# Final norm of three batches moved from VectorE to ScalarE, with an offset made on GpSimd

**Profile.** The page is one execution under the profiler, slowest core; times in us unless marked ns, Lnnn a source line. Parts: engine busy times, 40 slices in busy tenths (PEclk is TensorE's granted clock), DMA queues, the critical chain, the costliest instruction groups (busy, mean ns, idle before and its releaser), DMA issues.

```text
span 360.4 us, 7203 instructions
## 1 busy us (share of the span) xinstructions
PE 325.2 (90%) x2338; PEld 285.0 (79%) x2338; DVE 269.6 (75%) x893; ACT 165.4 (46%) x302; POOL 192.1 (53%) x204
## 2 busy tenths in 40 slices
PE   6969894959999999999999999999999899988980
PEld 2646553549978879999788799999999799978880
DVE  6699889697866878978787788987545788576436
ACT  1634534526554543655545446545555454554200
POOL 4064248760054553224454765846777446877852
PEclk9999897898999999999999999999999999999997
DMA  7948933342003124311111544213139312111152
GB/s 196 237 68 155 256 110 116 103 112 55 20 30 99 32 60 113 79 38 47 36 41 32 184 133 115 68 35 106 60 98 213 72 29 70 32 43 42 47 165 74
DMA packets 61246, 32.60 MB, mean 90 GB/s; under 512 B 15995, under 2 KB 58823, under 8 KB 61210
## 3 DMA queue, kind: packets, MB, share of 16 engines
q1 hardware_dynamic: 55322, 23.43, 26.8%
q0 software_dynamic: 4256, 7.94, 7.8%
q10 hardware_dynamic: 1632, 0.79, 0.8%
HBM read 19.01 MB, written 13.69 MB: 91 GB/s over the span
## 4 chain that ended last, share of the span: by engine, by line
PE 58%; DVE 15%; issue 10%; POOL 7%; DMA 6%; ACT 3%; DVEq 0%; POOLq 0%; SPq 0%; ACTq 0%
PE ps_o L795 18%; POOL slot_rows L1508 4%; DVE prod L1311 3%; PE bank L639 3%; PE bank L649 2%; PE pair0g L778 2%; PE bank L756 2%; PE bank L651 2%; PE ps_o L592 2%; PE pair1g L778 2%; PE pair0g L780 2%; PE pair0g L779 2%; PE bank L619 2%; DMA slot_in<-slot_rows 2%; PE pair0h L778 2%
## 5 line engine op out<-in xcount | busy, mean ns | idle before, releaser
L795 PE MATMUL ps_o<-proj_sb,hidden 128*104 128x128 f32 x768 | 96.4, 273 | 1.1 <-DVE o_sb L1323 1.0
L1508 POOL DMA_INDIRECT slot_rows<-x_rows,row_to x64 | 72.0, 1125 | 42.7 <-DVE prod L1311 24.8
L795 PEld LDWEIGHTS ps_o<-proj_sb,hidden 128*104 128x104 f32 x768 | 90.0, 170 | 2.7 <-ACT hidden L991 1.3
L1560 POOL DMA_INDIRECT picked<-expert_rows,row_from x48 | 50.1, 1045 | 35.3 <-DVE prod L1311 22.7
L984 ACT ACTIVATE gate_s<-pair0g,bgate_sb 128x308 f32<-128x308 f32 x64 | 33.1, 517 | 72.7 <-PE pair0g L780 71.2
L1311 DVE SCALAR_TENSOR_TENSOR prod<-pair1h,bfc_sb,gate_s 128x308 f32<-128x308 f32 x64 | 34.2, 535 | 22.7 <-ACT gate_s L984 22.5
L991 ACT ACTIVATE hidden<-prod 128x616 f32<-128x616 f32 x64 | 45.5, 711 | 9.5 <-DVE prod L1311 9.5
L1311 DVE SCALAR_TENSOR_TENSOR prod<-pair0h,bfc_sb,gate_s 128x308 f32<-128x308 f32 x64 | 34.2, 534 | 14.7 <-ACT gate_s L984 13.8
L1484 POOL TENSOR_TENSOR rstd<-shifted,power 128x4 f32<-128x4 f32 x24 | 25.2, 1055 | 37.1 <-DVE shifted L1080 36.8
L984 ACT ACTIVATE gate_s<-pair1g,bgate_sb 128x308 f32<-128x308 f32 x64 | 32.9, 515 | 24.2 <-PE pair1g L780 23.7
L778 PE MATMUL pair1g<-slotT_hi,gate_hi 128*128 128x308 f32 x64 | 25.9, 405 | 3.4 <-DVE prod L1311 3.2
(11 more groups left out here) (233 smaller groups left out, 743.3 us busy)
## 6 DMA issues: line engine op xcount, KB each, us to landing
slot_in<-slot_rows SPq DMA_DIRECT2D x20, 260.0 KB, 3.6
expert_rows<-o_sb SPq DMA_DIRECT2D x24, 156.0 KB
x_in<-in_L_attn_h SPq DMA_DIRECT2D x4, 512.0 KB, 5.5
x_rows<-in_L_ffn_w_gate SPq DMA_DIRECT2D x8, 256.0 KB, 4.1
x_rows<-in_L_ffn_w_c_fc SPq DMA_DIRECT2D x8, 256.0 KB, 4.3
proj_sb<-in_L_ffn_w_c_proj SPq DMA_DIRECT2D x8, 256.0 KB, 5.3
out<-picked SPq DMA_DIRECT2D x12, 128.0 KB, 3.0
slot_rows<-slot_in SPq DMA_DIRECT2D x5, 260.0 KB, 7.0
```

Source lines behind the costliest of these rows:

```text
L795: mm = nc.tensor.matmul(ps_o[0:PART, P * part:P * part + P], hidden[:, e % 2, c, PART * part:PART * part + PART], proj_sb[:, e, c, :], sta ...
L1508: nc.gpsimd.indirect_dma_start(out=slot_rows, out_offset=bass.IndirectOffsetOnAxis(ap=row_to[:, c:c + 1], axis=0), in_=x_rows[:, b, c // K ...
L1560: nc.gpsimd.indirect_dma_start(out=picked[:, j, k, :], out_offset=None, in_=expert_rows[b % 2], in_offset=bass.IndirectOffsetOnAxis(ap=row ...
```

**Old kernel.**

- median time of 3 runs: 362.22 us
- span of the profiled execution (its own time on this record): 360.4 us
- TensorE busy: 325.2 us (90%)
- VectorE busy: 269.6 us (75%)
- GpSimd busy: 192.1 us (53%)
- ScalarE busy: 165.4 us (46%)
- TensorE busy from 95 to 285 us: 186.9 of 190 us
- TensorE busy from 285 to 342 us (last period): 52.6 of 57 us
- one gate copy on ScalarE, 128x308: 0.517 us
- last power on GpSimd ends: 356.18 us
- last final norm on VectorE begins, its store is issued: 356.54, 357.16 us

**Computes.**

```python
x = _layernorm(x + attn(x))                 # two time-mix layers
x = _layernorm(x + ffn(x))                  # top-2 of 8 experts, at most 307 rows an expert and batch
# _layernorm: (x - mean) / sqrt(var + 1e-5), with no weight
# ffn: each token's two rows are gathered from its experts' outputs, weighted and added
```

**Modification.** The final norm of batches 0 to 2 is applied by ScalarE as `scale * x + offset` with a scale and an offset for each token. Behind each power GpSimd makes the offset in two more instructions, the product of mean and power and its negation, each behind a wait for the one before it. The points of the schedule stay as they were, now in ScalarE's queue; the last two quarters stand behind ScalarE's last loads.

```diff
+SCALAR_COMBINE = {3: [(2, 1)], 7: [(2, 2)], 12: [(2, 3)], 18: [(1, 0)]}
+SCALAR_COMBINE_LAST = {3: [(2, 1)], 7: [(2, 2)], 12: [(2, 3)], 17: [(1, 0)], 25: [(1, 1)]}
 # (the "final_norm" entries leave VECTOR_COMBINE and VECTOR_COMBINE_LAST)
...
         def _(act):
...
+            def final_norm(b, q):
+                act.wait_ge(y_offset_made, nth(b, QUARTERS, q + 1))
+                for j in range(QT * q, QT * q + QT):
+                    i = nc.scalar.activation(picked[:, j, 0, :], picked[:, j, 1, :], ACT.Identity,
+                                             bias=y_offset[:, j:j + 1], scale=y_rstd[:, j:j + 1])
+                i.then_inc(y_normed, 1)
...
             for q in range(1, QUARTERS, 2):
                 load_picks(act, q)
+            final_norm(LAST - 1, QUARTERS - 2)
+            final_norm(LAST - 1, QUARTERS - 1)
...
         def _(dve):
-            def final_norm(b, q):
-                dve.wait_ge(y_rstd_made, nth(b, QUARTERS, q + 1))
-                dve.wait_ge(y_moments_made, nth(b, QUARTERS, q + 1))
-                for j in range(QT * q, QT * q + QT):
-                    i = nc.vector.tensor_scalar(picked[:, j, 0, :], picked[:, j, 1, :], y_moments[:, j, 0:1],
-                                                y_rstd[:, j:j + 1], ALU.subtract, ALU.mult)
-                i.then_inc(y_normed, 1)
...
             copy_out(B - 1, E - 1)
-            final_norm(LAST - 1, QUARTERS - 2)
             last_stats(0)
...
             last_norm(3)
-            final_norm(LAST - 1, QUARTERS - 1)
...
             def final_rstd(b, q):
...
                 nc.gpsimd.tensor_tensor(y_rstd[:, tiles], y_shifted[:, tiles], power[:, 0:QT], ALU.pow)\
                   .then_inc(y_rstd_made, 1)
+                pool.wait_ge(y_rstd_made, nth(b, QUARTERS, q + 1))
+                nc.gpsimd.tensor_tensor(y_product[:, tiles], y_moments[:, tiles, 0:1].rearrange("p j o -> p (j o)"),
+                                        y_rstd[:, tiles], ALU.mult).then_inc(y_product_made, 1)
+                pool.wait_ge(y_product_made, nth(b, QUARTERS, q + 1))
+                nc.gpsimd.tensor_scalar(y_offset[:, tiles], y_product[:, tiles], -1.0, None, ALU.mult)\
+                  .then_inc(y_offset_made, 1)
```

More of the change, by code:

```diff
@@ L121 @@
 VECTOR_COMBINE = {1: [("first_sum", 2, 2)], 2: [("second_sum", 2, 2), ("sum_stats", 2, 2)],
[L122 to L125, removed]
+                  5: [("first_sum", 2, 3)], 6: [("second_sum", 2, 3)],
+                  7: [("sum_stats", 2, 3)], 10: [("first_sum", 1, 0)],
+                  11: [("second_sum", 1, 0)], 13: [("sum_stats", 1, 0)],
+                  29: [("first_sum", 1, 1)], 30: [("second_sum", 1, 1)],
                   31: [("sum_stats", 1, 1)]}
 VECTOR_COMBINE_LAST = {1: [("first_sum", 2, 2)], 2: [("second_sum", 2, 2), ("sum_stats", 2, 2)],
[L128 to L131, removed]
+                       5: [("first_sum", 2, 3)], 6: [("second_sum", 2, 3)],
+                       7: [("sum_stats", 2, 3)], 10: [("first_sum", 1, 0)],
+                       11: [("second_sum", 1, 0)], 13: [("sum_stats", 1, 0)],
                        18: [("first_sum", 1, 1)], 19: [("second_sum", 1, 1)], 20: [("sum_stats", 1, 1)],
-                       25: [("final_norm", 1, 1)], 26: [("first_sum", 1, 2)], 27: [("second_sum", 1, 2)],
+                       26: [("first_sum", 1, 2)], 27: [("second_sum", 1, 2)],
                        28: [("sum_stats", 1, 2)]}
@@ L301, in time_mix_moe @@
         y_rstd = sb("y_rstd", [P, TILES])
+        y_offset = sb("y_offset", [P, TILES])
+        y_product = sb("y_product", [P, TILES])
         pair = [[ctx.enter_context(nc.psum_tensor(f"pair{i}{n}", [P, 512], F32)) for n in "gh"] for i in range(2)]
@@ L429, in time_mix_moe @@
         y_rstd_made = sem("y_rstd_made")
+        y_offset_made = sem("y_offset_made")
+        y_product_made = sem("y_product_made")
         y_normed = sem("y_normed")
@@ L1027, in period @@
                             stages[name](b + 2, n)
+                    for behind, q in (SCALAR_COMBINE if b + 1 < B else SCALAR_COMBINE_LAST).get(point, ()):
+                        if b >= behind:
+                            final_norm(b - behind, q)
             for i, w in enumerate((Wk, Wv)):
@@ L1293, in gather_sum @@
                 sum_stats(b, q)
-            def final_norm(b, q):
-                dve.wait_ge(y_rstd_made, nth(b, QUARTERS, q + 1))
-                dve.wait_ge(y_moments_made, nth(b, QUARTERS, q + 1))
-                for j in range(QT * q, QT * q + QT):
-                    i = nc.vector.tensor_scalar(picked[:, j, 0, :], picked[:, j, 1, :], y_moments[:, j, 0:1],
-                                                y_rstd[:, j:j + 1], ALU.subtract, ALU.mult)
-                i.then_inc(y_normed, 1)
-            combine_stages = {"first_sum": first_sum, "second_sum": second_sum, "sum_stats": sum_stats, "final_norm": final_norm}
+            combine_stages = {"first_sum": first_sum, "second_sum": second_sum, "sum_stats": sum_stats}
             def product(b, e, j):
```

**Estimate beforehand.** TensorE was taken to bound the middle, the last batch's period and the tail to count; 0.65 + 0.55 + 0.45 - 0.4 = +1.25 us on 362.22 us gave 363.5 us, 8 times in 10 between 361.0 and 365.5 us.

**After the run.** New time over old: 1.0135, so slower.

The changed kernel takes 367.38 us (median of 4 runs, 366.67 to 367.97). The kernel before takes 361.92 us (4 runs, 361.24 to 362.65). The ratio is 1.0135, with a 95% interval of 1.0103 to 1.0167. The profiled executions span 365.2 and 360.4 us, a difference of 4.8 us.

The account below looks back on a forecast made before the run.

Parts of the forecast that it names:

- the middle of the kernel: From 95 to 285 us TensorE is busy 186.9 of 190 us; final-norm instructions leaving VectorE there should be worth nothing.
- 0.55 us of GpSimd's queue for each quarter: Behind each power, two small operations of 0.20 us and about 0.07 us for each wait were to cost 0.55 us.
- The four terms that were priced: Last period and tail: late gather +0.65 us, ahead of last sends +0.55, end +0.45, VectorE's final norm -0.4.
- The gather in the last period: Behind the power at 312.16 us, a late gather was to delay the next sum: about +0.65 us.
- Ahead of the last sends: The power at 335.64 us lies on the chain of waits ahead of the last sends: +0.55 us.
- The end: In the tail, power, two small operations and two ScalarE activations replace power and two VectorE operations, partly hidden: +0.45 us.
- The credit of 0.4 us: Early in the last period VectorE's final norm at 294.82 us, 0.51 us, leaves the chain; 0.4 us of it credited.
- ScalarE's price: At the end, each of two ScalarE activations was to take at most 0.52 us, from the 128x308 gate copy.
- The way to the other side: Last period: removed VectorE work and 2.43 us wait shorten TensorE's 4.4 us idle, about 360.0 us; faster by over 0.5%: 0.17.

**Why the prediction was wrong.**

**The main cause.** The two small GpSimd operations behind each power (the variance of a quarter of a batch, raised to -1/2) cost all of the loss, not ScalarE's share of the norm. With the norm on ScalarE and the two operations left out the kernel took 362.06 us, the same as before (ratio 0.9996, 0.9962 to 1.0030). With the norm left on VectorE and the two operations added it took 368.19 us, as slow as the change (ratio 1.0165, 1.0113 to 1.0216). They hold GpSimd's queue where it is the late engine: among the last batch's scatters in the second-last period (a period is one batch's pass through its experts), and among the gathers and sends of the last one. With unread copies of the operations behind two powers at the scatters alone it took 365.62 us, behind the other ten alone 366.43 us, after 361.80 us.

**The step that failed: the middle of the kernel was put at nothing, because TensorE is busy 186.9 of 190 us there.** The prediction used that busy share for what was taken away (VectorE's norm, whose move alone changed the time by nothing that could be measured) and gave no price to what was added to GpSimd in the same stretch. There GpSimd issues the last batch's 16 scatters one behind the other, and the load of that batch's slots, the inputs of its experts, waits for the last. Idle copies of the two operations at only two of the twelve powers, ahead of and among these scatters, made the kernel 3.8 us slower (365.62 us, ratio 1.0112, 1.0047 to 1.0178) though nothing read them. In the changed kernel the lateness came out one step earlier, at ScalarE's wait for the offset: TensorE stood idle 1.87 us, then ran 6 us at a mean granted clock of 0.72, and VectorE's products, which pace all engines, fell back 3.67 us.

**What the first reading of the result had wrong.** That wait looked like the cause. With ScalarE's norms put three or four points later the waits in mid-period were gone and the kernel took 368.06 us. The scatters ended 2.16 us later than before the change, TensorE stood 2.54 us at the slots' load instead of 0.46 us, and the products were 3.20 us late at the end of that period.

**The term that was mis-sized: 0.55 us of GpSimd's queue for each quarter.** Measured 0.90 us at the power of the last period that the prediction priced, and 1.33 us ahead of the first scatter (2.25 us from the power's start to the scatter's, after 0.92 us). The operations took 0.19 and 0.22 us, after 0.20 us priced, and the gaps ahead of them 0.08 and 0.09 us, close to the 0.07 us estimated; the gap to the next DMA instruction grew as well, from 0.19 to 0.51 us in one place, and to 0.93 us ahead of the first scatter.

**The term that was missing: the second quarter of the last period.** The prediction counted one late gather. By the next power GpSimd was 1.85 us behind its old times, and the last gather ahead of the following sum was issued 2.68 us later (330.38 against 327.70 us). The products went from 1.70 to 3.66 us late, which is 1.96 us that the sum did not have. Only about half of it is the later gather, whose 2.68 us exceed the products' 1.70 us by 0.98 us. The lines show that gather's issue and the sum that waits for it, first before and then after the change:

```profile
327.70 1.05 POOL L1560 DMA_INDIRECT picked<-expert_rows,row_from  x1 [0.30 <-issue]
330.33 0.65 DVE L1257 SCALAR_TENSOR_TENSOR picked<-picked,share,x_rows 128x128 f32<-128x128 f32 x2 [2.48 <-DMA picked<-expert_rows,row_from]
...
330.38 1.05 POOL L1546 DMA_INDIRECT picked<-expert_rows,row_from  x1 [0.30 <-issue]
334.04 0.61 DVE L1253 SCALAR_TENSOR_TENSOR picked<-picked,share,x_rows 128x128 f32<-128x128 f32 x2 [3.65 <-DMA picked<-expert_rows,row_from]
```

From issue to sum it took 3.66 us after 2.63 us. With the norm on ScalarE and no added operation it took 3.51 us, and with the norm on VectorE and both operations 2.59 us. So this 1.0 us does not go with the operations; what set it was not tried.

**What held, and where that was luck.** The four terms that were priced came out close. The gather in the last period was to cost 0.65 us, and the products fell back 0.70 us. That is luck in part: the queue lost 0.90 us instead of 0.55 us, but the sum began 2.69 us after the gather's issue instead of 2.91 us. Ahead of the last sends 0.55 us was forecast; from the last product to the last power it became 18.69 us after 18.16 us, 0.53 us more, though the queue there too lost 0.92 us (1.90 us from the power's start to the next send's, after 0.98 us). The end was to be 0.45 us longer (its stated parts, at the bound for ScalarE, add to 0.61 us); from the start of the last power to its store's issue it is 2.22 us after 1.67 us, 0.55 us more. The credit of 0.4 us for VectorE's lost work early in the last period was 0.5 us. Their sum is close to the 1.25 us forecast. ScalarE's price held too: one norm instruction took 0.488 us, under the bound of 0.52 us. An estimate from the Trainium skill, "ScalarE: Activation LUTs", section "What ACT_TABLE_LOAD costs", is 280 + 0.833 x 128 + 93 for the second pointer operand = 480 ns, and the trace, with 488 ns, agrees.

**The account.** The forecast terms (0.70 + 0.53 + 0.55 - 0.5 = 1.28 us) and the missed ones (3.67 us in the second-last period, of which 0.65 us was won back by its end, and 1.96 us late in the last) add to 6.3 us. The changed execution was 1.50 us ahead before the first of them, 1.20 us of it already at the first product, before any changed instruction had run. That leaves 4.8 us, the difference of the spans.

**The way to the other side.** The prediction's counter-case was 360.0 us, if less VectorE work shortened TensorE's idle time in the last period while GpSimd's additions hid. The kernel with no additions at all and the norm off VectorE took 362.06 us, so that gain was not there to be had.

**What stays open.** How much of the 5.5 us is the fallen clock: in the changed kernel's profile it was 1.7 us, but the clock did not fall after every stand of that size, and with the norm on VectorE and both operations the loss was 6.2 us while the profile held 1.00 from 90 to 345 us. Nor was it tried what lengthens the gap ahead of GpSimd's next DMA instruction; it is only shown that it goes with the two operations.

**What to carry to other kernels.**

Before adding work to an engine, look for the stretch where that engine's own queue is the late one, and price the work there: here an engine that was busy 53% of the span was the late one for 20 us of scatters behind which a load waited, while TensorE's busy share nearby was close to full. Price a small operation by the distance from its predecessor to the next instruction behind it, gaps and waits included, not by its own duration. When a wait looks like the cause, move it: if the time stays and the same lateness turns up one step further down, look at the engine that was waited for, and take its added work out alone.

**What was not expected of the hardware.**

- In this kernel a GpSimd operation of 0.2 us on two columns, made to wait for the one before it, cost far more than its duration: two of them, 0.41 us together, took 0.90 us of the queue. The idle gap ahead of the next indirect DMA was 0.19 us behind the power alone and 0.39, 0.48, 0.51 and 0.92 us behind the two, at different places.
- A stand of TensorE of about 2 us can cost nearly twice its length. After 1.87 us the granted clock was 0.72 over 6 us; with unread operations behind ten powers it was 0.60 over 3 us after a stand from 317 to 319 us. After other stands, as in the changed kernel's of 2.95 us that ended at 335.16 us, it stayed at 1.00. The Trainium skill, "TensorE: Matmul & The Clock Gate", section "What's actually happening", says that the throttled state is the default and activity releases it. The rows agree in that the clock fell only behind stands and came back under full work (1.00 again from 267 us, after TensorE was busy 6.00 of 6 us).
